# Layer routers, attention weights and queries moved earlier in a four-layer gated cross-attention kernel

### Which function is being tuned?

```python
x = x + tanh(g_xattn[0]) * L0_xattn(ctx, ctx, ln(x))   # 16 heads, 5 sampled key positions per query
x = x + tanh(g_ffn[0])   * L0_ffn(ln(x))               # 2 shared + 16 routed experts, the 4 most probable
x = x + tanh(g_xattn[1]) * L1_xattn(ln(x), ctx)        # 16 heads, additive mask, key padding
x = x + tanh(g_ffn[1])   * L1_ffn(ln(x))               # 8 experts, silu(h1) * h3, the 2 most probable, normalised
x = x + tanh(g_xattn[2]) * L2_xattn(ln(x), ctx)        # 16 heads, relu on every projection
x = x + tanh(g_ffn[2])   * L2_ffn(ln(x))               # fixed-point product, piecewise-linear gelu, product
x = x + tanh(g_xattn[3]) * L3_xattn(ln(x), ctx)        # 16 heads, scores overwritten where the mask is 0
x = x + tanh(g_ffn[3])   * L3_ffn(ln(x))               # 8 experts, the 2 most probable, 320 slots each, relu

# the choice of experts in layer 0 (the others are alike)
probs = softmax(xt @ router_w.T)
topk_p, topk_i = top_k(probs, 4)
gate = zeros_like(probs).at[token, topk_i].add(topk_p)
```

### What does the change do?

- The DMA of the attention weights is issued behind the sampled positions, and no longer waits for layer 0's attention output to be read.
- Layer 0's gates: VectorE's eight-largest instruction and a replacement of the matched values take the place of the comparisons of all pairs. The table that the comparisons of layer 1 still need is made later and smaller.
- The router of sequence 0 in layers 1 and 3 (products, shift and exponential) goes ahead of the second projection of the attention before it; the bias of layer 3's router becomes one product for all tokens. VectorE's first gated product (layer 1) and first remainder (layer 3) go ahead of the branch addition.
- The queries of the last attention are projected ahead of the last product of the quantised part, and ScalarE's norm goes ahead of its last rounding.
- In the attentions the norm of sequence 1 is computed behind the third score tile instead of ahead of the spread queries.
- In layer 0's mixture the second router's shift is read ahead of the masks, and the scales of layer 2 are made last. In layer 1's mixture keys and values are prepared later.
- Ten more warming products stand ahead of the first gathers.

```diff
@@ -220,7 +220,10 @@
         nmx = piece(B * NT * H).rearrange("p (b t h) -> p b t h", b=B, t=NT)
-        just_under = piece(256)
+        just_under = piece(64)
+        probs = piece(NT * 20).rearrange("p (t e) -> p t e", t=NT)
+        chosen = piece(NT * 20).rearrange("p (t e) -> p t e", t=NT)
+        largest = piece(NT * 8).rearrange("p (t e) -> p t e", t=NT)
 
@@ -540,8 +543,8 @@
 
+            sp.dma_start(att_sb, att.rearrange("p (a n) -> p a n", a=ATT)).then_inc(in_att, 16)
             sp.wait_ge(*out_read.after(0, B - 1))
-            sp.dma_start(att_sb, att.rearrange("p (a n) -> p a n", a=ATT)).then_inc(in_att, 16)
             for dst, src in ((am_sb[:, :, :], am_tok), (mb8[:, :], mbf_tok), (mb8T[:, :], mbf_T)):
@@ -799,7 +802,7 @@
                 tables(1)
-                keep_warm(8)
+                keep_warm(18)
                 for n in range(U):
@@ -835,8 +838,6 @@
                 pe.wait_ge(*xn_ready.after(s, b))
-                if b == 0:
-                    bank6_free(s, 0)
                 E.matmul(PSQ[3], AW[a]("wq"), xn[:, b, :], start=True, stop=True).then_inc(q_done.sem, 1)
@@ -851,6 +852,8 @@
                     pe.wait_ge(*(qs_dve if g % 2 else qs_act).after(a, b, 0))
+                if (b, g) == (0, 1):
+                    bank6_free(2 * a + 2, 0)
                 out = PSQ[(3, 6)[g % 2]]
@@ -938,17 +941,21 @@
                     pe.wait_ge(*ln_log.after(2 * a + 3, 0))
+                if b and a != 1:
+                    pe.wait_ge(*lg_shift.after(a // 2 + 1, 0))
                 E.matmul(PSQ[6], AW[a]("wo"), oT, start=True, stop=True).then_inc(out_done.sem, 1)
                 s = 2 * a + 2
-                project_q(a, 0)
-                norm_center(s, 1)
+                if a != 2:
+                    project_q(a, 0)
                 for g in range(G):
                     scores(a, 0, u)
-                    if u == 7:
+                    if u == 2:
+                        norm_center(s, 1)
+                    if u == 9:
                         norm_var(s, 1)
@@ -992,27 +999,35 @@
                     ffn1_up(0, 0)
+                    router(1, 3, 0, 6, F1("rw"), None)
                     ffn1_up(0, 1)
                     pe.wait_ge(*pT_ready.after(a, 1, H - 1))
-                    for n in range(3):
-                        ffn3_up(0, n)
+                    ffn3_up(0, 0)
+                    pe.wait_ge(in_f3, 16)
+                    router(2, 7, 0, 6, F3("rw"), R("gb"))
+                    ffn3_up(0, 1)
+                    ffn3_up(0, 2)
                 project_out(a, 1)
                 ne = GATES[r][0]
-                if r:
+                if r and b:
                     bank6_free(s, b)
+                elif r:
+                    pe.wait_ge(*out_read.after(s - 1, 0))
+                    pe.wait_ge(*st_read.after(2 * r - 2, 1, NT * G - 1))
                 pe.wait_ge(*xn_ready.after(s, b))
+                if bias is not None:
+                    E.matmul(PSQ[bank][:, 0:NT * ne].rearrange("p (t e) -> p t e", t=NT), ones_row[:, :],
+                             bias.unsqueeze(1).broadcast_to([1, NT, ne]), start=True, stop=False)
                 for t in range(NT):
-                    out = PSQ[bank][:, t * ne:(t + 1) * ne]
-                    last = E.matmul(out, xn[:, b, t * 128:(t + 1) * 128], rw, start=True, stop=bias is None)
-                    if bias is not None:
-                        last = E.matmul(out, ones_row[:, :], bias, start=False, stop=True)
+                    last = E.matmul(PSQ[bank][:, t * ne:(t + 1) * ne], xn[:, b, t * 128:(t + 1) * 128], rw,
+                                    start=bias is None, stop=bias is None or t == NT - 1)
                 last.then_inc(lg_done.sem, 1)
@@ -1115,8 +1130,8 @@
             def ffn1(b):
-                router(1, 3, b, 6, F1("rw"), None)
                 if b:
+                    router(1, 3, b, 6, F1("rw"), None)
                     pe.wait_ge(*yg_ready.after(0, b - 1, 7))
@@ -1132,10 +1147,9 @@
                         ffn1_up(b, n)
-                    if n == 2:
-                        kv_spread(1, b)
                     if n == 3:
                         transpose_gates(1, b, 6)
+                        kv_spread(1, b)
                     if n == 5:
@@ -1171,8 +1185,8 @@
 
+                kv_project(2, 0)
                 norm_center(5, 1)
-                kv_project(2, 0)
                 kv_spread(2, 0)
@@ -1185,6 +1199,7 @@
                 ffn2_down(1, 2)
+                project_q(2, 0)
                 ffn2_down(1, 3)
@@ -1201,11 +1216,6 @@
             def ffn3(b):
-                if b == 0:
-                    pe.wait_ge(in_f3, 16)
-                if b == 0:
-                    router(2, 7, b, 6, F3("rw"), R("gb"))
-
                 def down(n):
@@ -1484,6 +1494,8 @@
                 inverse_sums(a, 1)
+                if a != 1:
+                    router(a // 2 + 1, 0)
 
@@ -1503,10 +1515,10 @@
                         gate_rows(0, b, 4)
+                    if b == 0 and j == 2:
+                        norm_square(1, 1)
                     if j == 2:
                         kv_prepare(0, b)
-                    if b == 0 and j == 2:
-                        norm_square(1, 1)
                     if b == 0 and j == 5:
@@ -1527,9 +1539,11 @@
             def ffn1(b):
-                router(1, b)
-                kv_prepare(1, b)
+                if b:
+                    router(1, b)
                 for n in range(16):
+                    if n == 2:
+                        kv_prepare(1, b)
                     act.wait_ge(*up1_done.after(b, n))
@@ -1577,11 +1591,12 @@
                         norm_square(6, 0)
+                norm_rstd(6, 0, tables=True)
                 rounded(7)
-                norm_rstd(6, 0, tables=True)
 
             def ffn3(b):
-                router(2, b)
+                if b:
+                    router(2, b)
                 for n in range(32):
@@ -1958,6 +1973,8 @@
                 link(V.tensor_scalar(b2x[:, 1:2], tg[:, 5:6], 1.0 / 256, None, ALU.mult))
+                tie = C("tie").rearrange("p (e j) -> p e j", e=16)[:, 0:8, 0:8]
+                link(V.tensor_scalar(just_under.rearrange("p (e j) -> p e j", e=8), tie, -(2.0 ** -24), 1.0, ALU.mult, ALU.add))
                 V.tensor_scalar(b1x[:, :], F2("b1"), 256.0, None, ALU.mult).then_inc(b2_ready.sem, 1)
@@ -2089,10 +2106,17 @@
                 norm_scale(s + 1, 0)
+                if a != 1:
+                    router(a // 2 + 1, 0, 6, (0,))
                 normalise(a, 1)
+                if a == 0:
+                    gated(0, 0)
                 if a == 1:
                     quantise(1)
+                if a == 2:
+                    dve.wait_ge(*relu3.after(0, 0))
+                    rest(h_lo[:, 0, :], hid2[:, 0, :], lo3.sem)
                 add_branch(s, 1, AW[a]("bo"), relu=a == 1)
@@ -2114,16 +2138,28 @@
                     link(V.reciprocal(g4[:, 2, :], g4[:, 1, :]))
+                    if r == 0:
+                        link(V.tensor_tensor(probs[:, :, 0:16], ex, tok(2), ALU.mult))
+                        for t in range(NT):
+                            last = V.max(out=largest[:, t, :], in_=probs[:, t, 0:16])
+                        link(last)
+                        link(V.memset(largest[:, :, topk:8], -1.0))
+                        for t in range(NT):
+                            last = V.match_replace(out=chosen[:, t, :], in_to_replace=largest[:, t, :],
+                                                   in_values=probs[:, t, :], imm_value=0.0)
+                        link(last)
+                        link(V.tensor_tensor(gates_of(r, b)[:, :, 0:16], probs[:, :, 0:16], chosen[:, :, 0:16], ALU.subtract))
+                        return
                     link(V.tensor_tensor(p, ex, tok(2), ALU.mult))
                     pe_ = p.unsqueeze(3).broadcast_to([128, NT, ne, ne])
-                    if r < 2:
-                        under = just_under.rearrange("p (e j) -> p e j", e=16)[:, 0:ne, 0:ne]
+                    if r == 1:
+                        under = just_under.rearrange("p (e j) -> p e j", e=8)
                         link(V.tensor_tensor(cmp2, pe_, under.unsqueeze(1).broadcast_to([128, NT, ne, ne]), ALU.mult))
                         link(V.tensor_tensor(cmp2, pj, pe_, ALU.is_equal))
-                if 2 in parts and r < 2:
+                if 2 in parts and r == 1:
                     link(V.tensor_tensor(cmp1, p.unsqueeze(2).broadcast_to([128, NT, ne, ne]), cmp2, ALU.is_gt))
@@ -2134,9 +2170,7 @@
                 ga = gates_of(r, b)[:, :, 0:ne]
-                if r == 0:
-                    link(V.scalar_tensor_tensor(ga, rank, float(topk), p, ALU.is_lt, ALU.mult))
-                elif r == 1:
+                if r == 1:
                     link(V.scalar_tensor_tensor(one, rank, float(topk), p, ALU.is_lt, ALU.mult))
@@ -2213,10 +2247,11 @@
                     if b == 0 and j == 4:
```

(44 more changed lines are left out.)

### What does the profiler show before the change?

One profiled execution on the slowest core, in us unless ns is written; L12 is line 12 of the kernel. 1 busy time (PEld: TensorE's weight loads), 2 busy tenths in 40 slices (PEclk: granted clock), 3 DMA queues, 4 the chain that ended last, 5 costly groups with the idle time before them and its releaser, 6 DMA issues.

```text
span 666.7 us, 7903 instructions
## 1 busy us (share of the span) xinstructions
PE 563.0 (84%) x2918; PEld 226.3 (34%) x2944; DVE 402.9 (60%) x736; ACT 298.2 (45%) x509; POOL 77.9 (12%) x88
## 2 busy tenths in 40 slices
PE   8899999786979997996996889464789788997996
PEld 3333444332334433332332323121233233343342
DVE  2966777848663535656665364879544325575565
ACT  3523313133726363443445545794352533652552
POOL 3000000113200000242351000000000000112023
PEclk9879999977999997999997799686779796998999
DMA  5695640192000000000000000000000000000000
GB/s 174 168 209 148 159 119 1 36 388 120 1 28 1 1 0 1 0 2 0 1 0 1 0 1 0 1 0 0 0 1 1 0 1 0 1 0 17 0 1 16
DMA packets 6199, 26.72 MB, mean 40 GB/s; under 512 B 1354, under 2 KB 2922, under 8 KB 4178
## 3 DMA queue, kind: packets, MB, share of 16 engines
q1 hardware_dynamic: 6162, 26.22, 13.5%
HBM read 25.53 MB, written 0.69 MB: 39 GB/s over the span
## 4 chain that ended last, share of the span: by engine, by line
PE 66%; DVE 19%; issue 8%; ACT 5%; POOL 1%; DMA 1%; another core or an unknown queue 0%; DVEq 0%; POOLq 0%; ACTq 0%
PE ps L568 8%; PE ps L570 7%; PE ps L569 7%; PE ps L671 5%; PE ps L918 4%; PE ps L928 3%; PE ps L919 3%; PE ps L931 3%; DVE early L2015 3%; PE ps L582 2%; PE ps L731 2%; PE ps L592 2%; PE ps L1044 2%; PE ps L868 2%; PE ps L876 1%
## 5 line engine op out<-in xcount | busy, mean ns | idle before, releaser
L1717 DVE TENSOR_TENSOR work<-work 128x512 bf16<-128x512 f32 x96 | 72.1, 754 | 48.6 <-ACT work L1589 33.0
L1589 ACT ACTIVATE work<-ps,f_sb 128x512 f32<-128x512 f32 x64 | 43.3, 687 | 44.3 <-PE ps L570 44.3
L2015 DVE TENSOR_REDUCE early<-ps 128x4 f32<-128x308 f32 x96 | 40.3, 476 | 27.1 <-PE ps L876 18.4
L568 PE MATMUL ps<-xn,arena 128*128 128x512 bf16 x124 | 50.0, 403 | 5.6 <-DVE work L2235 5.1
L570 PE MATMUL ps<-xn,arena 128*128 128x512 bf16 x125 | 50.0, 400 | 0.5 <-issue 0.4
L671 PE MATMUL ps<-work,early 78*32 78x512 bf16 x640 | 47.1, 423 | 2.7 <-DVE work L1809 2.4
L569 PE MATMUL ps<-xn_lo,arena 128*128 128x512 bf16 x125 | 48.6, 389 | 0.5 <-issue 0.4
L1433 ACT ACTIVATE work<-ps 77x512 f32<-77x512 f32 x64 | 34.6, 589 | 27.2 <-PE ps L919 27.1
L1685 POOL TENSOR_TENSOR work<-work 128x512 f32<-128x512 f32 x28 | 38.4, 1372 | 57.4 <-DVE work L2184 55.6
L1648 POOL TENSOR_TENSOR work<-work 128x512 bf16<-128x512 f32 x24 | 25.0, 1042 | 167.9 <-DVE work L2235 130.8
L918 PE MATMUL ps<-work,early 128*77 128x512 bf16 x96 | 39.9, 416 | 2.9 <-ACT work L1422 2.7
(11 more groups left out here) (324 smaller groups left out, 1074.5 us busy)
## 6 DMA issues: line engine op xcount, KB each, us to landing
work<-i_rows SPq DMA_DIRECT2D x20, 640.0 KB, 5.0
arena<-f3big SPq DMA_DIRECT2D x1, 4096.0 KB, 24.3
arena<-f SPq DMA_DIRECT2D x1, 3076.0 KB, 13.8
f_sb<-f SPq DMA_DIRECT2D x1, 1160.0 KB, 6.9
arena<-att SPq DMA_DIRECT2D x1, 772.5 KB, 4.3
early<-f SPq DMA_DIRECT2D x1, 514.5 KB, 14.9
x<-xT SPq DMA_DIRECT2D x2, 256.0 KB, 3.5
outT<-x SPq DMA_DIRECT2D x2, 256.0 KB, 2.0
```

The lines of the kernel that those rows point to most:

```text
L568: E.matmul(out, w, high(r), start=start, stop=False)
L1589: A.activation(hid2[:, n % 4, :], PSQ[n % 4], ACT.Relu, bias=F3("b1")[:, n:n + 1]).then_inc(relu3.sem, 1)
L1717: ins = V.tensor_tensor(out, src, high(src), ALU.subtract)
L2015: V.tensor_reduce(nmx[:, b, t, HG * g:HG * g + HG], score_bank(b, u)[:, 0:HG * M].rearrange("p (h m) -> p h m", h=HG), AX.X, ALU.max, nega ...
```

### How fast was the old version?

| | |
|---|---|
| median of 3 runs | 677.58 us (675.24 to 678.28) |
| the profiled execution | 668.81 us, span 666.7 us |
| TensorE busy | 563.0 us, 84% of the span |
| VectorE busy | 402.9 us, 60% |
| ScalarE busy | 298.2 us, 45% |
| GpSimd busy | 77.9 us, 12% |
| chain that ended last | PE 66%, DVE 19%, issue 8%, ACT 5%, POOL 1%, DMA 1% |
| attention weights, issue to landing | 772.5 KB, 4.3 us |

### Faster or slower?

Change in run time: -3.3%.

The changed kernel took 645.13 us in the median (643.28 to 649.71, four executions) beside 677.93 us for the kernel before (675.24 to 678.41, four). The ratio is 0.9666, with an interval of 0.9613 to 0.9719; on the 677.58 us before this is 655.0 us. The kernel before took 675 to 679 us in most of its executions and 664 to 671 us in some, the profiled one among them, and the ratio is formed from the quicker executions of both kernels alone, so it lies nearer to 1 than the quotient of the medians, 645.13 / 677.93 = 0.952.

What follows compares the result with a forecast made beforehand. The prediction saw one long chain alternating between TensorE, busy 84% of the span, and the engines feeding it, and priced TensorE's waits and low clock. Terms summed to 21.5 us, less some 2 for new waits: 658 us, range 649 to 668.

Steps and rivals of the forecast that it cites:

- end and mixture of layer 0 (early weights, gates, second router, clock): Layer 0's end into layer 1's first products: wait removed, gates 2.5 us shorter, clock and second router about 2 each; together 8.5.
- router of the last layer moved ahead of the projection: Last layer: router with bias, eight products of some 0.51 us, fills an existing wait; slot counting waits longer; about 4.5 us.
- norm off the queries' path in layer 2's attention, later key preparation: Layer 2's attention, norm taken off the queries' path, and the later key preparation: estimated together at 1.5 us.
- warming products ahead of the gathers: Ahead of the first gathers, clock 0.51: VectorE busy 8.57 of 10 us, so only about 0.5 us.
- router of layer 1's mixture moved: Before layer 1's mixture: 3.21 us wait behind the first gated product, no longer waiting for router, keys, table load; about 4.
- queries ahead of the last quantised product: Last attention: queries at 471.19 waited 3.01 us and now precede the quantised tail; about 2.5 us.
- new waits: Whole kernel: some 2 us taken off the sum of 21.5 us for waits the change opens.
- a gap costs twice: After the gap ahead of layer 1's first key product: mean clock 0.71; without the gap about 2 us back.
- The way to end slower: VectorE, ahead of the branch addition, awaits the table load, delaying projections; shortened gaps reappear as low clock; about 683 us; slower 0.04.

### Why was the prediction right about the direction and wrong in three terms?

The main cause of the outcome is TensorE's clock, above all in layer 0. Of the 24.4 us between the profiled executions 18.1 are TensorE's busy time, 563.0 us before and 544.9 after for nearly the same products; idle time gave 6.3, and the mean granted clock rose from 0.903 to 0.935. Waits in front of its products were closed or filled with warming products, and the products that follow now run at the upper of the two levels, 2.4 GHz. The largest part, 13.5 us, lies in layer 0: 3.1 up to the first mixture product and 10.4 from there to layer 1's norm product. With only the parts that act in layer 0 put into the kernel before (early weights, gates by the eight-largest instruction, the second router's shift ahead of the masks, 18 warming products) the ratio to the kernel before was 0.981 (0.966 to 0.995), where the whole change has 0.967, and the span was 16.7 us shorter. The granted clock over the first gathers rose from 0.51 to 1.00, over the first 12 us of layer 0's mixture from 0.71 to 1.00.

The terms, in the order of their measured size:

| step of the prediction | predicted, us | measured between the profiled executions, us |
|---|---|---|
| end and mixture of layer 0 (early weights, gates, second router, clock) | 8.5 | 10.4 |
| router of the last layer moved ahead of the projection | 4.5 | 3.6; 1.0 in two other kernels with the same move |
| norm off the queries' path in layer 2's attention, later key preparation | 1.5 | 3.2 + 0.4, of which 2.4 also came without these edits |
| warming products ahead of the gathers | 0.5 | 3.1; taken from the changed kernel, 11.7 ahead of the router and 15 in all |
| router of layer 1's mixture moved | 4 | 2.9 |
| keys and values ahead of the norm product in the quantised part | none | 1.4 |
| the last layer's second router, bias in one product, and the rest | none | 1.3 - 0.5 |
| queries ahead of the last quantised product | 2.5 | 0.5 |
| new waits | -2 | -1.9, in layer 1's attention |

**Right: layer 0's end, and that a gap costs twice.** The prediction counted the wait for the attention weights (2 us), the shorter gates (2.5), the second router (2) and 2 us of clock. The mechanism holds. From layer 0's router to layer 1's norm product TensorE was idle 6.6 us less, about as priced, and busy 3.7 us less for the same 154 products: the clock's part was sized too small. With the weights fetched late again TensorE waited 2.57 us and the stretch lost 5.6. The Trainium skill, "TensorE: Matmul & The Clock Gate", section "HAM oscillation — how this bites in real kernels", tells of products that wait for a DMA and then start at the low clock; the trace with late weights agrees, with 2.57 us of wait and products of 0.61 us behind it instead of 0.38 to 0.40. With the gates formed by comparisons again TensorE waited 2.02 and 1.05 us for the first sequence's gates and the branch addition, 1.09 us more behind the second's, and the stretch lost 9.1 of the 10.4. Either change brings the mean clock of 12 us around its first gap to 0.72. The two losses sum to more than the gain, so the gaps are not separate terms. The changed kernel still has one such gap in this stretch: it waits 3.31 us at 140.76 and runs at the lower clock for some 5 us behind it.

**Wrong: the price of the warming products.** They were priced at 0.5 us because VectorE was busy 8.57 of 10 us in the first gathers and was taken as what sets the pace. VectorE did 16 operations in that stretch before and after; TensorE was the engine that fell behind. With 8 warming products it waited 2.37 us for VectorE in front of the first gather and then took about 105 ns for each product of the gather instead of 58; with 18 it waited 0.21 us. The f32 product between the gathers starts at 39.06 us before (L645) and at 35.52 after (L648), and in the kernel before VectorE then waits 1.94 us for TensorE. So a high busy share showed work that ran beside TensorE, not the limit. With 8 warming products instead of 18 the changed kernel took 660.18 us instead of 645.13, and its clock was 0.50 from 30 to 60 us while its rows show TensorE busy all the time. Being busy did not raise the clock there. The Trainium skill, "TensorE: Matmul & The Clock Gate", section "What's actually happening", puts it that "the default state is throttled, and activity releases the throttle"; as far as the rows tell activity, the trace with 8 products differs, with 30.00 busy us of 30 at 0.50, and the measurement decides. With 18 products the clock was 1.00 from 10 to 60 us in five of six kernels. The sixth, the one with the gates by comparisons, was at 0.50 from 40 to 56 us; TensorE had waited 1.60 us for VectorE ahead of it, where the five waited 0.30 to 1.48, and whether this is the cause stays open. Into the kernel before, the same products alone brought 4.7 us up to layer 0's router and 3.7 in all between the profiled executions, but its quickest execution, 663.85 us, is below all four with the products (664.71 to 673.56), so what they are worth there is not shown.

**Wrong: the queries ahead of the last quantised product.** The 3.01 us wait in front of them was priced at 2.5 us. It shrank to 2.10, and the query product came 4.2 us further forward than the stage before it; but 3.6 of that was gone by the projection of the same attention. Timeline of the changed kernel behind the query product:

```profile
449.54 0.75 DVE L2327 TENSOR_SCALAR y_tmp<-ps,b2x 128x512 f32<-128x512 f32 x1 [2.08 <-PE ps L1182]
...
450.85 0.69 DVE L2330 TENSOR_TENSOR x<-y_tmp,x 128x512 f32<-128x512 f32 x1
...
452.44 0.38 PE L859 MATMUL ps<-work,l_sb 128*128 128x512 bf16 x1 [2.93 <-DVE work L1732]
...
453.91 0.63 PE L859 MATMUL ps<-work,l_sb 128*128 128x512 bf16 x1
```

VectorE does the three operations of the branch's end (449.54 to 451.5 us) before it forms the queries' remainder, so TensorE waits 2.93 us for the remainder and then runs products at 0.61 to 0.63 us instead of 0.38. The norm product of the second sequence, which stood in this gap before, had been moved away. With it put back in layers 1 and 3 the remainder products follow right behind the norm product, at 0.38 to 0.40 us, though VectorE's order is the same, and the stage took 62.3 us instead of 65.2 (65.7 before). The step that failed: the product's own wait was priced, and not that another edit of the same change opens the next one, behind VectorE's program.

**Wrong: moving the norm product off the queries' path is a gain.** It was priced for layer 2's attention, together with the later key preparation, at 1.5. That stage gained 3.2 us; from one query product to the next it took 19.8 us instead of 21.4. But in the kernel with layer 0's parts alone, which leaves the norm product in its place, the stage gained 2.4 us and that way took 19.8 us too, at a granted clock of 0.88 instead of 0.68. So at most about 0.8 of the 3.2 us can be the move's, and whether it gains at all in that layer stays open. The same move in layer 1's attention, which the prediction didn't price, cost 1.9 us. With the move undone in layers 1 and 3 the kernel took 640.94 us instead of 645.13, which is not clear of the spread of their executions; but the way from one sequence's query product to the next was 17.5 us instead of 19.3 in layer 1, 23.2 instead of 25.7 in layer 3. There the norm product had filled TensorE's wait for the remainder.

**Nearly right: the two moved routers.** They brought 2.9 and 3.6 us where 4 and 4.5 were forecast. In layer 1's mixture the gap of 3.21 us fell to 0.40, but TensorE then waits 2.84 us for the gated product at 250.24, a wait that the kernel before doesn't have; the stage's clock rose from 0.92 to 1.00, and 1.9 of its 2.8 us are busy time. It took 39.5 to 39.8 us in five kernels with this move and 42.2 to 42.4 in three without it. In the last layer the slot counting then waited longer for VectorE, as foreseen, 3.33 us instead of 1.47, and the delayed projection waited 2.47 us instead of 1.42. That stage took 52 us in three kernels without the move and 48.3 to 48.4 in three with it, but 50.9 in the two others with it (late weights, and 8 warming products), so 3.6 us is its upper end. The prediction left out that the biases were merged into one product for all rows. In the last layer's second router that is seen by itself. Timeline before, from the first product of the router to the next other product:

```profile
603.08 0.28 PE L1013 MATMUL ps<-f_sb,xn 128*128 128x8 f32 x2
...
605.50 0.40 PE L568 MATMUL ps<-work,arena 128*128 128x512 bf16 x1
```

and after:

```profile
580.09 0.40 PE L1026 MATMUL ps<-rows_sb,ones_row 1*128 1x32 f32 x2
...
581.34 0.39 PE L571 MATMUL ps<-work,arena 128*128 128x512 bf16 x1
```

2.42 us became 1.25, which is 1.2 of the last 1.3 us. Moving and merging were not separated by a run for the first router of the last layer, so how its 3.6 us divide stays open.

**The way to end slower did not come about.** It was that VectorE waits for ScalarE's table load ahead of the branch addition and holds up the projections. In layer 1's mixture the gated product went to VectorE at 245.15 us, before the branch addition at 246.47, and TensorE waited 0.40 us.

**The range.** By the ratio the changed kernel stands at 655.0 us, inside 649 to 668; the median of its own executions, 645.13, lies 4 us below the low end. What is missing from the sum of 19.5 us (the measured one is 24.4) lies above all in three places: 2.6 us up to the first mixture, 1.9 in layer 0's end and mixture, and 2.1 in layer 2's attention and the key preparation ahead of it. That the total came so near is partly luck: the warming products brought more than priced, the queries and the routers less, and the 2 us taken off for new waits match a loss that a term priced as a gain brought, the moved norm product.

### What carries over to other kernels?

Where the trace shows a low granted clock, price a gap in front of TensorE by the products behind it as well as by its own length, and look for the next gap of the same stretch: here 2.57 us of wait cost 5.6. Do not take an engine's high busy share as the pace while TensorE's clock is low in the same stretch; ask which rows get longer with the clock. Before a product is moved off a path, look at which wait it fills there: the norm product takes 1.02 us, and moved out of its gap in layer 1's attention it cost 1.9.

### What did the runs show of the hardware?

Unexpected was that TensorE can stay at the lower clock while its rows show no idle time: 0.50 over 30.00 busy us of 30 in the kernel with 8 warming products, and 0.50 over 16.00 of 16 in the one with comparisons (the ends of products in these rows are modelled). Short waits were followed by the lower clock: one of 2.37 us (first gather), one of 2.57 (late weights), and one of 1.66 us in the queries of layer 1's attention, close behind another of 2.17. Behind the last two, bf16 products took 0.59 to 0.63 us and started every 0.42 us, where they take 0.38 to 0.40 us elsewhere and start every 0.22. A wait of 1.48 us in the gathers of the changed kernel was not followed by it. The eight-largest operation took about 0.1 us for 16 values on 128 partitions (0.41 for four), and loading and replacing 0.08 and 0.17.
